# A decoder kernel: router ahead of the gate products and exponential on ScalarE in gated feed-forwards; all tiles normalised ahead of the residuals in self-attention

**Profile.** How to read it: one execution, slowest core, us unless ns; L and a number is a source line. 1 busy time by engine, 2 the same in 40 slices (tenths; PEclk the granted TensorE clock), 3 DMA queues, 4 the chain that set the end, 5 groups by cost and what they waited for, 6 DMA issues and landing times. The chain is left out here.

```text
span 1072.3 us, 15700 instructions; the slowest of 8 cores (1066.7 to 1072.3 us)
## 1 busy us (share of the span) xinstructions
PE 869.9 (81%) x4936; PEld 683.3 (64%) x4936; DVE 698.8 (65%) x2528; ACT 413.0 (39%) x997; POOL 316.6 (30%) x514
## 2 busy tenths in 40 slices
PE   6896869669989887788686785867898899889867
PEld 3564748356869766566575574756776768666557
DVE  4644635555631349999999999999983521454344
ACT  3551323323334355354343333334432244453233
POOL 1000041320011205464535445556670021200022
PEclk9896969878989899798899797888668869889878
DMA  4003000204030000000000000000003020000210
GB/s 115 1 1 114 6 21 1 80 1 158 1 113 2 11 1 1 1 1 1 1 1 1 1 1 1 1 1 2 2 2 133 28 89 1 10 1 1 83 50 7
DMA packets 2820, 27.97 MB, mean 26 GB/s; under 512 B 561, under 2 KB 817, under 8 KB 1714
## 3 DMA queue, kind: packets, MB, share of 16 engines
q1 hardware_dynamic: 2738, 26.96, 7.3%
HBM read 26.83 MB, written 0.13 MB: 25 GB/s over the span
## 5 line engine op out<-in xcount | busy, mean ns | idle before, releaser
L2421 DVE MAX8 top<-arena_even 128x8 f32<-128x192 f32 (+30 forms) x473 | 168.1, 407 | 0.0
L2426 DVE MATCH_REPLACE8 arena_even<-top,arena_even 128x264 f32<-128x264 f32 (+46 forms) x409 | 157.5, 403 | 0.0
L221 POOL TENSOR_TENSOR ln_rstd<-ln_var,consts 128x1 f32<-128x1 f32 x44 | 24.9, 567 | 394.9 <-DVE ln_var L191 392.8
L2314 ACT ACTIVATE arena_odd<-Dk,nb 128x264 f32<-128x264 f32 (+31 forms) x64 | 36.1, 565 | 136.5 <-POOL Dk L2109 136.2
L2194 PE MATMUL ps_c<-post_over,arena_odd 128*128 128x128 f32 (+1 forms) x384 | 72.2, 324 | 13.0 <-ACT ST L2033 6.1
L2173 PE MATMUL ps_m<-arena_even 128*128 128x264 f32 (+55 forms) x112 | 48.1, 517 | 39.2 <-ACT arena_even L2288 39.2
L1513 DVE SCALAR_TENSOR_TENSOR X<-ps_y,cw,X 128x128 f32<-128x128 f32 x90 | 25.7, 345 | 82.8 <-PE ps_y L1360 82.8
L2194 PEld LDWEIGHTS ps_c<-post_over,arena_odd 128*128 128x128 f32 (+1 forms) x384 | 55.9, 212 | 23.2 <-issue 10.2
L2022 PE MATMUL ps_c<-QB,KT 128*128 128x128 f32 (+1 forms) x336 | 53.2, 324 | 21.2 <-ACT AT L2334 20.4
L2107 POOL TENSOR_SCALAR Dk<-Dt,kth 128x520 f32<-128x520 f32 (+24 forms) x25 | 49.4, 1974 | 65.8 <-DVE kth L2437 65.8
L2022 PEld LDWEIGHTS ps_c<-QB,KT 128*128 128x128 f32 (+1 forms) x336 | 49.1, 226 | 21.9 <-issue 21.9
(11 more groups left out here) (422 smaller groups left out, 2175.4 us busy)
## 6 DMA issues: line engine op xcount, KB each, us to landing
arena_even<-w_dram SPq DMA_DIRECT2D x1, 4180.0 KB, 16.1
arena_odd<-w_dram SPq DMA_DIRECT2D x1, 4100.0 KB, 15.3
arena_odd<-w_dram SPq DMA_DIRECT2D x1, 3460.0 KB, 14.7
arena_even<-w_dram SPq DMA_DIRECT2D x1, 3076.0 KB, 12.3
arena_even<-w_dram SPq DMA_DIRECT2D x1, 2944.0 KB, 11.7
arena_odd<-w_dram SPq DMA_DIRECT2D x1, 2306.0 KB, 10.3
arena_even<-w_dram SPq DMA_DIRECT2D x1, 2057.5 KB, 9.8
arena_even<-w_dram SPq DMA_DIRECT2D x1, 1024.0 KB, 10.2
```

The lines of the kernel that those rows point to most:

```text
L2421: dve.max(eight(g, r, half), source(g, r, half)).then_inc(step[g % 2], 1)
L2426: dve.match_replace(source(g, 1, half), eight(g, r, half), source(g, r, half), -BIG).then_inc(step[g % 2], 1)
```

**Timings so far.**

| | value |
|---|---|
| median of the runs | 1070.05 us (1069.7 to 1076.15) |
| profiled execution | 1074.08 us |
| its span, slowest of 8 cores | 1072.3 us (1066.7 to 1072.3 us) |
| PE, PEld busy | 869.9 (81%), 683.3 (64%) |
| DVE, ACT, POOL busy | 698.8 (65%), 413.0 (39%), 316.6 (30%) |
| granted TensorE clock, core 0 | 0.862 |

**Task.**

```python
x = hidden_states.reshape(-1, D)
scores = jax.nn.softmax(x @ gate_w.T, axis=-1)
top_scores, sel = jax.lax.top_k(scores, K)      # K = 2 of E = 8
...
h = jax.nn.silu(jax.lax.ragged_dot(x_sorted, w1, gs)) * jax.lax.ragged_dot(x_sorted, w3, gs)
return jax.lax.ragged_dot(h, w2, gs)            # H = 256
...
weighted = y * scores_sorted[:, None]           # summed over the two experts of a token
```

**Modification.** In the gated feed-forwards the router's matmuls move ahead of expert 0's; VectorE takes the logits and subtracts their maximum ahead of `x_low`; the exponential becomes a ScalarE activation, and the power on GpSimd goes with its constant. The rest of the routing stands behind expert 0's two `hT` products. With top2softmax the maximum and the exponential are taken over all eight logits and masked afterwards, which leaves three VectorE operations out. The Silu table is no longer brought at the end of the sublayer before. In self-attention all tiles are normalised before the first residual. The given and argmax routings keep their order.

```diff
-TABLES = {2: ACT.Silu, 3: ACT.Exp, 5: ACT.Gelu, 6: ACT.Exp, 8: ACT.Gelu, 9: ACT.Exp, 11: ACT.Silu}
+TABLES = {3: ACT.Exp, 5: ACT.Gelu, 6: ACT.Exp, 8: ACT.Gelu, 9: ACT.Exp}
...
 # self_attention, VectorE
-                for t in range(nq + 1):
-                    if t < nq:
-                        normalise(t)
-                    if t >= 1:
-                        residual(t - 1)
+                for t in range(nq):
+                    normalise(t)
+                for t in range(nq):
+                    residual(t)
...
 # feed_forward, GpSimd
-                    if e == 1 and routing in ("softmax2", "top2softmax"):
-
-                        pool.wait_ge(lx_ready, 1)
-                        pool.tensor_tensor(e_x[:].rearrange("p t e -> p (t e)"), core.const("euler")[:, 0:NT * E],
-                                           e_x[:].rearrange("p t e -> p (t e)"), ALU.pow).then_inc(ex_ready, 1)
...
 # TensorE
+                if gated:
+                    route()
                 for e in range(NE + 1):
...
-                        if e == 0 and k == 0 and not given:
+                        if e == 0 and k == 0 and routing == "argmax":
                             route()
...
 # ScalarE
                 keep_high(1)
                 act.activation(x_high[:], xnT[:, 0:S], ACT.Copy).then_inc(x_high_ready, 1)
+                if gated:
+
+                    act.wait_ge(lx_ready, 1)
+                    act.activation(e_x[:], e_x[:], ACT.Exp).then_inc(ex_ready, 1)
...
 # VectorE
+                def take_logits():
+
+                    dve.wait_ge(routed, 1)
+                    chain.done(dve.tensor_copy(scores, ps_r[:, 0:NT * E].rearrange("p (t e) -> p t e", t=NT)))
+                    chain.wait()
+
+                def shift_logits():
+
+                    chain.done(dve.tensor_reduce(small[:, 0, :], scores, AX, ALU.max))
+                    chain.wait()
+                    dve.tensor_tensor(e_x[:], scores, small[:, 0, :].unsqueeze(2).to_broadcast([P, NT, E]),
+                                      ALU.subtract).then_inc(lx_ready, 1)
...
+                def finish_routing():
+
+                    if routing == "softmax2":
+                        dve.wait_ge(ex_ready, 1)
+                        divide(scores)
+                        choose()
+                        chain.done(dve.tensor_tensor(cw[:, :, 0:E], hit[:, :, 0:E], scores, ALU.mult))
+                    elif routing == "top2softmax":
+                        choose()
+                        dve.wait_ge(ex_ready, 1)
+                        chain.done(dve.tensor_tensor(e_x[:], e_x[:], hit[:, :, 0:E], ALU.mult))
+                        chain.wait()
+                        divide(cw[:, :, 0:E])
+                    chain.wait()
...
+                if gated:
+                    take_logits()
+                    shift_logits()
+                keep_low()
...
                             dve.tensor_tensor(hT[:, e % 2, k, :], act_h[:, i % 2, :], ps_g[:, i % 2, 0:S], ALU.mult).then_inc(hid_ready, 1)
+                        if e == 0:
+                            finish_routing()
                     if e >= 1:
                         accumulate(e - 1)
```

More of the change, by code:

```diff
@@ L55 @@
 CONST, NCONST = columns(("ident", P), ("head8", NH), ("head64", NH), ("expert_no", E), ("minus_half", NT), ("minus_one", 2), ("later", 8), ("own", SHARE),
-                        ("stack_head", 4), ("stack_one", 4), ("stack_any", 1), ("euler", NT * E))
+                        ("stack_head", 4), ("stack_one", 4), ("stack_any", 1))
 STACK, ROLES = 4, 4
@@ L1434, in _, with keep_low @@
                 chain = Chain(dve, dve_done)
-                dve.wait_ge(x_high_ready, 1)
-                dve.tensor_tensor(x_low[:], xnT[:, 0:S], x_high[:].bitcast(F32), ALU.subtract).then_inc(x_low_ready, 1)
+                def keep_low():
+                    dve.wait_ge(x_high_ready, 1)
+                    dve.tensor_tensor(x_low[:], xnT[:, 0:S], x_high[:].bitcast(F32), ALU.subtract).then_inc(x_low_ready, 1)
+                scores = logit[:, :, 0:E]
+                def take_logits():
+                    dve.wait_ge(routed, 1)
+                    chain.done(dve.tensor_copy(scores, ps_r[:, 0:NT * E].rearrange("p (t e) -> p t e", t=NT)))
+                    chain.wait()
@@ new lines, in shift_logits, with divide @@
+                def shift_logits():
[3 more added lines that the diff above has]
+                                      ALU.subtract).then_inc(lx_ready, 1)
+                def divide(out):
+                    chain.done(dve.tensor_reduce(small[:, 1, :], e_x[:], AX, ALU.add))
+                    chain.wait()
+                    chain.done(dve.reciprocal(small[:, 2, :], small[:, 1, :]))
+                    chain.wait()
+                    chain.done(dve.tensor_tensor(out, e_x[:], small[:, 2, :].unsqueeze(2).to_broadcast([P, NT, E]), ALU.mult))
+                    chain.wait()
@@ new lines, in choose @@
+                def choose():
+                    for t in range(NT):
+                        chain.done(dve.max(top[:, t, :], logit[:, t, 0:E]))
+                    chain.wait()
+                    chain.done(dve.memset(top[:, :, picks:8], -BIG))
+                    chain.wait()
+                    for t in range(NT):
+                        chain.done(dve.match_replace(hit[:, t, 0:15], top[:, t, :], logit[:, t, :], BIG))
+                    chain.wait()
+                    chain.done(dve.tensor_scalar(hit[:, :, 0:E], hit[:, :, 0:E], BIG, None, ALU.is_ge))
+                    chain.wait()
@@ L1437, in _ @@
                 if NE > E:
                     chain.done(dve.memset(cw[:, :, E:NE], 1.0))
+                if not given:
+                    chain.done(dve.memset(logit[:, :, E:15], -BIG))
+                if gated:
+                    take_logits()
+                    shift_logits()
+                keep_low()
                 if given:
@@ L1449, in _ @@
                     chain.wait()
[L1450 to L1504, removed]
@@ L1506, in accumulate @@
+                elif routing == "argmax":
+                    take_logits()
+                    choose()
+                    dve.tensor_copy(cw[:], hit[:, :, 0:E]).then_inc(cw_ready, 1)
+                    dve.wait_ge(cw_ready, 1)
                 def accumulate(e):
@@ L2594, in _constants @@
         "stack_one": -(p[:, None] == 32 * np.arange(4)[None] + 24).astype(np.float32),
-        "euler": np.full((P, NT * E), np.e, np.float32),
         "stack_any": -(p[:, None] % 32 == 24).astype(np.float32),
```

**Estimate beforehand.** The prediction took TensorE to wait for VectorE, and VectorE for the routing. Gains of 8.5 + 4.5 (feed-forwards) + 2.4 us (self-attention), less 1 us, gave 1070.05 - 14.4 = 1055.6 us, between 1050 and 1061 us.

**After the run.** Faster: a run takes 1.6% less time than it did.

The changed kernel takes 1055.21 us (median of 4 runs, 1054.99 to 1056.34). The kernel before, run beside it as well, takes 1072.01 us over its 4 runs (1069.7 to 1076.15). The ratio is 0.984, with a 95% interval of 0.9807 to 0.9873. The prediction was 1055.6 us.

The account below looks back on a forecast made before the run.

Parts of the forecast that it names:

- The idle stretches: TensorE's waits ahead of expert 1: 7 us of layer 0's feed-forward and 4 us of the last one's would go.
- The router at the front: Both gated feed-forwards: router new on the path at half clock, some 2 us each, against 0.9 and 1.9 us before.
- the way to the other side: Silu waits behind exponential and table loads, cold router delays everything, clock stays half: 1072 us; chance within 1% 0.21.
- The clock: Products behind the pauses: full clock could return up to 5 us; counted 1.5 us in layer 0, 0.5 us in the last.
- That limit: Feed-forwards: VectorE's routing, about 3 and 2 us, ends last before expert 2, limiting what the clock returns.
- Self-attention: Layer 0's four residuals, 1.3 us of VectorE each, run back to back; the last begins 2.4 us earlier.
- Layer 3's: Layer 3's self-attention: two tiles, for which the order was the same, so nothing gained.
- One microsecond was taken off: Deduction of 1 us from the summed gain, for the clock not rising in time.
- The exponential: Gated feed-forwards: the exponential becomes short, against GpSimd's power of 5.43 us in layer 0; no separate gain counted.
- The table load: Feed-forwards: the Silu table load, 1.28 us, falls while TensorE makes the first gate product.
- The sum: Whole kernel: 8.5 + 4.5 + 2.4 = 15.4 us, less 1 us, a gain of 14.4 us.

**Why the prediction was right, and where a term stood in the wrong place.**

**Main cause.** The time fell because TensorE no longer waits for VectorE's routing in the two gated feed-forwards: layer 0's went from 58.3 to 49.0 us, the last, up to its last addition to the residual, from 32.9 to 28.0 us. The new order does this by itself: with the router in front and expert 0's hidden products ahead of the choice, but the old power on GpSimd, the two take 48.75 and 28.3 us.

**The idle stretches.** The prediction counted 7 and 4 us from the waits of TensorE ahead of expert 1. From the first product of the sublayer to the first of expert 1 it was 14.3 and 10.3 us and is 7.2 and 5.3 us, so 7.1 and 5.0 us went. The router at the front, counted at 2 us each at the half clock, delays the gate products by 136.32 - 134.62 = 1.7 us in layer 0, where it stood at the full clock before and took 0.95 us, and by 1023.11 - 1021.04 = 2.1 us in the last. It also earns this: with the router put back between the gate products the two feed-forwards are 0.2 and 1.6 us longer, as Silu then waits behind the exponential and its table load. The prediction had named that, Silu waiting behind the exponential and its table load, as the way to the other side; here it costs far less.

**The clock.** The prediction counted 1.5 and 0.5 us for products that no longer run at the half clock. In layer 0 the two hidden halves of expert 1 took 159.5 - 152.2 = 7.3 us behind 8.14 us of idling, mostly at a granted 0.50, and take 5.2 us now at 1.00, so 2.1 us came back. That it is the pause that costs this was shown with the kernel before, with idle matmuls in the wait: VectorE was as late as ever, the granted clock stayed at 1.00, and the sublayer was 2.7 us shorter (55.55 us). By the Trainium skill, TensorE: Matmul & The Clock Gate, Part 1, "the default state is throttled, and activity releases the throttle"; this run agrees. In the last feed-forward nothing came back up to expert 2 (14.5 us to its first product before, 9.5 now, the same 5.0 us as up to expert 1): TensorE was at the half clock from the start, and when it rose, VectorE, with its routing just done, let TensorE wait for 0.50 us. That limit the prediction foresaw; it expected it in layer 0 too, but there the routing took only 2.3 us instead of 3, mostly as one of its operations (the comparison that makes `hit`) took 0.18 us instead of 0.74, and TensorE did not wait ahead of expert 2. The total of this term, 2.1 us against 2.0, is right by luck: the 0.5 us of the last feed-forward failed, and layer 0 gave more.

**Self-attention.** The prediction counted 2.4 us; measured are 3.0 us, and 4.0 us with this part of the change alone (medians of cores that differ by up to 2.8 us). The four residuals start over 3.30 us, not 6.46. The estimate took 1.3 us for each, but the second followed the first by 0.93 us and the others by 1.2 us. Layer 3's, with two tiles, did not move, as predicted (78.2 and 78.3 us).

**What was missed.** One microsecond was taken off because the clock might not rise in time in the feed-forwards. The loss came elsewhere: the attention behind layer 0's feed-forward, whose instructions nothing touched, got 1.7 us longer, 43.95 to 45.61 us, and the cross-attention after it 0.4 us. Core 4, the same work of that attention in two stretches, up to the key transposes (`ps_t`) and from there to VectorE's first maximum, before and then changed:

```profile
195.59:200.74 5.15, 4.30 (x6) 1.70 (x6) 0.00 (x0) 2.66 (x5) 4.29 (x17) 0.70 0.75 208
200.74:204.19 3.45, 3.45 (x23) 2.86 (x24) 0.00 (x0) 0.60 (x1) 0.00 (x0) 1.00 0.84 291
```

```profile
183.57:189.75 6.18, 5.44 (x7) 1.86 (x7) 0.00 (x0) 2.77 (x5) 4.29 (x17) 0.57 0.61 198
189.75:193.78 4.03, 4.03 (x23) 3.15 (x24) 0.00 (x0) 0.60 (x1) 0.00 (x0) 0.82 0.53 225
```

The first stretch is 1.0 us longer: the clock rises from 0.50 to 1.00 some 5.3 us into the sublayer, where it rose after 3.0 us before. The second is 0.6 us longer: the clock falls to 0.50 again for 3.4 us, and before the change it did not. That makes 1.6 of the 1.7 us. The kernels in which this feed-forward got shorter by 8 us or more show both (medians of 45.5 to 45.6 us); with the idle matmuls only the late rise is there (45.0 us). Every core of the kernel with the self-attention part alone has 43.9 to 44.0 us but one, which shows the late rise with its feed-forward as long as before (44.97 and 58.37 us). So the loss goes with the shorter feed-forward, but its first part is not bound to it, and what decides was not tried.

**The exponential.** The prediction gave no separate share to it, and in the changed kernel it has next to none: with the order alone layer 0's feed-forward is as fast and the last one 0.4 us slower. Not foreseen was how much it does alone: the kernel before with only the exponential moved to ScalarE has layer 0's feed-forward at 49.9 us, since 5.9 us of the wait go and the pause that is left (2.25 us) no longer costs the clock. The two parts do not add up. In the last sublayer it gains 0.9 us of 5.0.

**The table load.** It takes 1.28 us in this trace (1283 ns by the Trainium skill, ScalarE: Activation LUTs, What ACT_TABLE_LOAD costs), and falls beside expert 0's hidden products, as predicted: in layer 0 it ends 1.4 us before Silu's operands are there, in the last sublayer 0.2 us after them.

**The sum.** On medians of the cores: -9.3 - 5.0 - 3.0 + 1.7 = -15.6 us, and -15.2 us with the 0.4 us of the cross-attention, against 14.4 predicted. From the 1070.05 us that the prediction started from, the measured gain is 14.8 us. That the total came within 0.4 us is partly luck: the idle stretches and self-attention gave 1.1 and 0.6 us more than counted, and the attentions behind took 2.1 us where 1 was taken off. Between the medians of all runs the gain is 16.8 us; the kernel before spreads over 1069.7 to 1076.15 us, and in its profiled execution four cores took 44.7 us or more for a sublayer that the change does not touch, the other four 41.05 us.

**What to carry to other kernels.**

When an engine stands on the chain of another with work that is needed later, put the product that releases the other first, and the late work behind it: it then costs only what a later product still waits for. Here a power of 5.81 us on GpSimd cost nothing behind it, and one of 3.02 us cost 0.4 us in the last sublayer, by what it pushed back on GpSimd. Before taking the gain of two parts of a change as their sum, ask whether both cut the same wait. And count a long pause of TensorE at more than its length: behind 8.1 us of it the next products ran at half the clock here, 2.1 to 2.7 us on top; behind 2.25 us they did not. A shorter stage can then change the clock in the stage behind it, so look there too.

**What the runs showed of the hardware.**

- In layer 0's feed-forward the clock went with the length of the pause: behind 2.25 us of idling expert 1 ran at 1.00, behind 8.14 us at 0.50.
- With one sublayer shortened, the clock in the next one was another: 1.7 us given back by instructions that nothing touched.
- ScalarE went from the exponential over the table load to Silu in 1.52 us, from start to start (1025.81, 1026.04 and 1027.33 us, with the router between the gate products): 0.21 us of exponential and 1.28 us of load. The Trainium skill, ScalarE: Activation LUTs, What ACT_TABLE_LOAD costs, counts a drain of about 1.38 us beside the load; no such time stands between these three.
- VectorE's subtraction for `x_low` took 1.17 us beside GpSimd's, and 0.68 us behind it. The kernel before, then the changed one, both on core 4:

```profile
138.01 1.41 POOL L1302 TENSOR_TENSOR w_low<-arena_even,w_high 128x256 fp32r<-128x256 f32 x2 [2.60 <-SPq L1294]
138.79 1.17 DVE L1436 TENSOR_TENSOR x_low<-xnT,x_high 128x512 fp32r<-128x512 f32 x1 [3.01 <-ACT x_high L1407]
```

```profile
137.06 0.68 DVE L1438 TENSOR_TENSOR x_low<-xnT,x_high 128x512 fp32r<-128x512 f32 x1
```

In the last feed-forward, over 256 columns, the same subtraction took 0.43 us beside GpSimd's and 0.42 us behind it, so it was not slower there. The price was on the other engine: GpSimd's two took 1.59 us, where they take 1.41. Some of the routing's small operations, which take 0.18 us otherwise, took 0.52 to 0.74 us beside GpSimd's subtractions, as this one of the kernel before on core 0:

```profile
150.44 0.74 DVE L1481 TENSOR_SCALAR hit<-hit 128x32 f32<-128x32 f32 x1
```
